# Sparse graph attention: pairs of row blocks share 13 gathered slots, and the neighbour search folds eight column ranges

## The edit

- A turn takes a pair of blocks (16 turns). The pair has one entry of 15 slots: the own row of the first block, 13 gathered ones, the own row of the second. The first block uses slots 0 to 8, the second 6 to 14, so three gathered slots are shared: a row that needs such a slot in the first block has it, else the second block's. A row that doesn't fit is flagged. The entries form a ring of three pairs, where it was one of four blocks.
- Keys: the columns are folded eightfold, so a block has one segment of 512 and one MAX8; 8 key matmuls, one of 128 columns that takes the diagonal out, and one for the column numbers. Each row's degree comes from the mask's own accumulation.
- VectorE searches at the end of a turn: two blocks a turn, three in turns 3, 5, 7 and 9; six blocks are searched ahead of the loop.
- The head has a third adjacency buffer (in the storage of `prod` and `gT`), and its copies are spread differently over ScalarE and VectorE. The biases are loaded to all rows; `b_proj` is added to x on VectorE in the head.
- The list of flagged rows is made ahead of turn 11, in one go, and has room for two sets of 128 rows, of 17 and 9 slots, as two more units at the end. The last two groups' feed-forward part uses other PSUM banks, and their residual is added on VectorE.

The core of the diff:

```diff
-SEG = 512
-RING = 2
 G = 4
 NG = NB // G
-RINGS = 4
-FIRST = 4
-TWICE = (5, 10, 15, 20)
-SEARCHED = NB - FIRST - len(TWICE)
 CHUNK = 8
 NCH = NB // CHUNK
-HALF = N // 2
-NSEG = HALF // SEG
+
+FOLD = 8
+QW = N // FOLD
+SEG = 512
+NSEG = QW // SEG
 VSEG = N // SEG
-SELF = 1
-S1 = SELF + 8
-S2 = SELF + 16
-COL1 = float(HALF + N - 1)
-COL2 = float(2 * N - 1)
+TOP = float(2 * N - 1)
+HIT = float(N)
+
+KEEP = 8
+W = 1 + KEEP
+T = 13
+SHARED = 2 * KEEP - T
+ALONE = T - KEEP
+ENTRY = T + 2
+RINGP = 3
+B_ROW = T + 1 - KEEP
...
+FIRST = 3
+THREE = (3, 5, 7, 9)
+SEARCHED = NP - FIRST - len(THREE) // 2
+LISTED = SEARCHED + 2
...
+        def adj_place(b):
+
+            if b == 2:
+                return third_adj, s_adj[2], 1
+            j = b if b < 2 else (b - 1) % 2
+            return adj_sb[:, j, :], s_adj[j], 1 if b < 2 else (b - 1 - j) // 2 + 1
+
...
+            load_adj(0)
...
+            sp.wait_ge(a_xn, 1)
+            load_adj(1)
+            load_adj(2)
             store_kv(0, 2)
...
+            for p in range(NP):
+                if 1 <= p < NP - 2:
+                    load_self(p + 2)
+                if p >= 7 and p % 2 == 1:
+                    store((p - 7) // 2)
+                for b in SOUGHT[p + 1]:
+                    load_adj(b)
...
+            def gather(p):
+                e = p % RINGP
+                pool.wait_ge(s_idx, 2 * p + 2)
+                wait_past(pool, s_pv, 2 * (p - RINGP + 1))
                 pool.nop(nofuse=True)
-                for s in range(8):
-                    gather_rows(slots[:, S1 * r + SELF + s, :], kv_dram[:, :], idx[:, r, s:s + 1], s_gather[r])
...
+            for p in range(LISTED + 1):
+                gather(p)
+
+            pool.wait_ge(s_vnum, 5)
             pool.wait_ge(s_mask, NB)
-            gather_rows(adj_sb[:, 0, :], adj[:, :], vrow[:, 0:1], s_vadj)
-            for r in range(2, G):
-                gather(NB - G + r, r)
+            for t in range(2):
+                gather_rows(adj_sb[:, t, :], adj[:, :], vload[:, t:t + 1], s_vadj[t])
             pool.wait_ge(s_q_stored, 16)
-            gather_rows(slots[:, RINGS * S1, :], kv_dram[:, :], vrow[:, 0:1], s_vload)
-            gather_rows(vq[:, 0, :], q_dram[:, :], vrow[:, 0:1], s_vload)
-            gather_rows(xs[:, NB, :], x[:, :], vrow[:, 0:1], s_vload)
-            pool.wait_ge(s_idx, NB + 1)
-            for s in range(16):
-                gather_rows(slots[:, RINGS * S1 + SELF + s, :], kv_dram[:, :], vidx[:, s:s + 1], s_vgather)
+            for t in range(2):
+                gather_rows(vq[:, t, :], q_dram[:, :], vload[:, t:t + 1], s_vload)
+                gather_rows(xs[:, NB + t, :], x[:, :], vload[:, t:t + 1], s_vload)
+            for p in range(LISTED + 1, NP):
+                gather(p)
...
+            for t in (0, 1):
+                row, n, first = V_ROW[t], (S0, S1)[t], (0, S0 - 1)[t]
+                gather_rows(v_slots[:, row, :], kv_dram[:, :], vload[:, t:t + 1], s_vgather[t])
+                for s in range(n - 1):
+                    gather_rows(v_slots[:, row + 1 + s, :], kv_dram[:, :], vidx[:, first + s:first + s + 1],
+                                s_vgather[t])
...
+            def make_mask(b):
+                j = b % 2
+                place, landed, times = adj_place(b)
+                act.wait_ge(landed, 16 * times)
+                wait_past(act, s_keys, NSEG * (b - 1))
+                act.activation(mask[:, j, :], place, ACT.Square,
+                               accum_out=degree[:, b:b + 1]).then_inc(s_mask, 1)
...
+            def share(p):
+
+                j = p % 2
+                dve.wait_ge(s_cand, NSEG * (2 * p + 2))
+                if NSEG > 1:
+                    dve.wait_ge(s_top, 2 * p + 2)
+                dve.tensor_copy(keys[:, p, KEEP:2 * KEEP], other_keys[:, j, ::-1]).then_inc(s_found, 1)
+                dve.wait_ge(s_found, 3 * p + 1)
+                mine, theirs = keys[:, p, ALONE:KEEP], keys[:, p, KEEP:KEEP + SHARED]
+                dve.scalar_tensor_tensor(out=spare[:, j, :], in0=mine, scalar=HIT, in1=theirs,
+                                         op0=ALU.is_lt, op1=ALU.mult).then_inc(s_found, 1)
+                dve.wait_ge(s_found, 3 * p + 2)
+                wait_past(dve, s_idx, 2 * (p - 1))
+                dve.tensor_tensor(shared_keys[:, j, :], mine, spare[:, j, :], ALU.max).then_inc(s_found, 1)
...
+            def search(b):
+
+                for i in range(NSEG):
+                    m = NSEG * b + i
+                    dve.wait_ge(s_keys, m + 1)
+                    dve.nop(nofuse=True)
+                    found = keys[:, b // 2, 0:KEEP] if b % 2 == 0 else other_keys[:, b // 2 % 2, :]
+                    dst = found if NSEG == 1 else cand[:, b % 2, 8 * i:8 * i + 8]
+                    dve.max(out=dst, in_=ps[:, KEYS + m % 2, :]).then_inc(s_cand, 1)
+                if NSEG > 1:
+                    dve.wait_ge(s_cand, NSEG * (b + 1))
+                    dve.max(out=found, in_=cand[:, b % 2, :]).then_inc(s_top, 1)
+
...
+            def turn(p):
+
+                blocks = SOUGHT[p]
+                for each in (head_sums, shut_empty, maximum, less_maximum):
+                    each(p)
+                if p + 1 < NP:
+                    products(p + 1)
+                if p % 2 == 1 and p >= 3:
+                    g = (p - 3) // 2
+                    scale_rows(g)
+                    normalise(g, group_rows(g))
+                weights(p)
+                weigh(p)
+                for b in blocks[0:1]:
+                    search(b)
+                    if b % 2 == 1:
+                        share(b // 2)
+                if p % 2 == 0 and p >= 2:
+                    g = (p - 2) // 2
+                    dve.wait_ge(s_x2, p)
+                    moments(g, group_rows(g))
+                for b in blocks[1:]:
+                    search(b)
+                    if b % 2 == 1:
+                        share(b // 2)
+
+            dve.wait_ge(s_mask, 3)
+            products(0)
+            for p in range(SEARCHED):
+                turn(p)
...
+            def find_keys(b):
...
+                for i in range(NSEG):
+                    m = NSEG * b + i
+                    bank = ps[:, KEYS + m % 2, :]
+                    wait_past(pe, s_cand, m - 1)
+                    for q in range(FOLD):
+                        pe.matmul(bank, ident_w[:, q, :], mask[:, b % 2, QW * q + SEG * i:QW * q + SEG * (i + 1)],
+                                  start=(q == 0), stop=False)
+                    q, c = P * b // QW, P * b % QW - SEG * i
+                    if 0 <= c < SEG:
+                        pe.matmul(bank[:, c:c + P], ident_w[:, q, :], minus[:, :], start=False, stop=False)
+                    pe.matmul(bank, key_ones[:, :], column_key[:, SEG * i:SEG * (i + 1)], start=False,
...
+            def turn(p):
+                blocks = SOUGHT[p]
+                even = p % 2 == 0
+                if p >= 1:
+                    sum_block(p - 1, 0)
+                    sum_block(p - 1, 1)
+                if p == SEARCHED:
+                    flag_sums()
+                    list_rows()
+                if even:
+                    if p >= 6:
+                        down((p - 6) // 2, (p - 6) // 2, range(2, G), True)
+                    if p >= 1:
+                        attention_out(p - 1)
+                    for b in blocks:
+                        find_keys(b)
+                    if p >= 4:
+                        up((p - 4) // 2)
+                else:
+                    for b in blocks[0:1]:
+                        find_keys(b)
+                    attention_out(p - 1)
+                    if p >= 5:
+                        down((p - 5) // 2, (p - 5) // 2, range(2), False)
+                    for b in blocks[1:]:
+                        find_keys(b)
+                    if p >= 3:
+                        transpose_rows((p - 3) // 2)
+                if p == LISTED - 1:
+                    v_keys()
+
+            def flag_sums():
...
+            sum_block(NP - 1, 0)
+            sum_block(NP - 1, 1)
+            attention_out(NP - 1)
+            pe.wait_ge(s_cand, ALL_KEYS + VKEYS)
+            up_late(6)
+            down(5, 5, range(2, G), True)
+            sum_block(V0, 0)
+            transpose_rows(7)
+            attention_out(V0)
+            up_late(7)
+            sum_block(V1, 0)
+            attention_out(V1)
+            pe.wait_ge(s_res, NG - 2)
+            down_late(6, RES, gT)
+            transpose_rows(LN_V, 2)
+            down_late(7, OWN, late_gT)
+            up_late(FF_V, 2)
+            pe.wait_ge(s_vsearch, 17)
+            pe.wait_ge(s_x2, NP + 2)
+            pe.matmul(check, ones[:, :], vstat[:, 8:9], start=True, stop=True).then_inc(s_vcheck_ps, 1)
+            down_late(FF_V, ATT, gT, 2)
```

More of the change, by code:

```diff
@@ L153, in graph_layer @@
         xnT = sb("xnT", [P, 2, G * P])
+        degree = sb("degree", [P, NB])
+        keys = sb("keys", [P, NP, 2 * KEEP])
```

(215 more changed lines are left out.)

1144 lines of the change are left out of this document (525 added, 619 removed).

## The program it belongs to

```python
qkv = layer_norm(x, g1, be1) @ w_qkv
q, k, v = split(qkv)                      # (n, heads, 16) each
scores = einsum('nhd,mhd->hnm', q, k) * SCALE
scores = where(adj != 0, scores, -inf)
out = einsum('hnm,mhd->nhd', softmax(scores), v).reshape(n, 128) @ w_proj + b_proj
x = x + out
h2 = layer_norm(x, g2, be2)
return x + gelu(h2 @ w1 + b1) @ w2 + b2   # 128 -> 512 -> 128
```

## Baseline

| | before |
|---|---|
| median of 3 runs | 461.86 us |
| the profiled execution's own time | 460.86 us |
| its span | 459.1 us |
| PE (TensorE matmul) busy | 329.0 us, 72% |
| DVE (VectorE) busy | 337.2 us, 73% |
| ACT (ScalarE) busy | 243.1 us, 53% |
| POOL (GpSimd) busy | 295.3 us, 64% |
| DMA | 103.40 MB, mean 225 GB/s |
| chain that ended last | PE 34%, DVE 24%, issue 15%, ACT 10%, DMA 8%, POOL 4% |

### Profiler output for the unedited kernel

The page is one execution under the profiler, slowest core; times in us unless marked ns, Lnnn a source line. Parts: engine busy times, 40 slices in busy tenths (PEclk is TensorE's granted clock), DMA queues, the critical chain, the costliest instruction groups (busy, mean ns, idle before and its releaser), DMA issues.

```text
span 459.1 us, 6188 instructions
## 1 busy us (share of the span) xinstructions
PE 329.0 (72%) x1811; PEld 229.7 (50%) x1811; DVE 337.2 (73%) x816; ACT 243.1 (53%) x375; POOL 295.3 (64%) x307
## 2 busy tenths in 40 slices
PE   0677855677767777789869788988666719599970
PEld 0555531555435553456437465555555616485750
DVE  7853556887698779968979997899999726969300
ACT  1536766554475545965696777666201531536420
POOL 7007477777777777777777777777778777760000
PEclk9989997887897889989999998999978958899996
DMA  8996998966798778976969897977231352310000
GB/s 225 390 302 218 336 356 330 350 234 242 255 398 295 257 253 288 361 264 232 359 229 402 315 330 252 335 232 208 77 82 42 91 201 77 87 50 0 24 23 10
DMA packets 45455, 103.40 MB, mean 225 GB/s; under 512 B 13241, under 2 KB 36037, under 8 KB 41204
## 3 DMA queue, kind: packets, MB, share of 16 engines
q1 hardware_dynamic: 25888, 81.79, 48.5%
q0 software_dynamic: 13344, 20.36, 14.8%
q10 hardware_dynamic: 6186, 0.81, 1.3%
HBM read 112.22 MB, written 8.45 MB: 263 GB/s over the span
## 4 chain that ended last, share of the span: by engine, by line
PE 34%; DVE 24%; issue 15%; ACT 10%; DMA 8%; POOL 4%; SPq 1%; DVEq 0%; POOLq 0%; ACTq 0%
PE ps L1283 13%; DVE cand L836 6%; DVE pv L998 5%; DMA adj_sb<-in_adj 5%; ACT mask L572 5%; PE ps L1316 5%; POOL slots L497 4%; PE ps L1231 3%; PE ps L1248 2%; ACT gT L660 2%; DMA adj_sb<-in_adj,vrow 2%; PE ps L1249 2%; PE ps L1250 2%; PE ps L1301 2%; DMA slots<-kv_table,idx 2%
## 5 line engine op out<-in xcount | busy, mean ns | idle before, releaser
L497 POOL DMA_INDIRECT slots<-kv_table,idx x256 | 257.5, 1006 | 84.3 <-issue 81.8
L1283 PE MATMUL ps<-ident,pv 128*128 128x128 f32 x610 | 92.5, 318 | 48.7 <-DVE pv L998 48.7
L572 ACT ACTIVATE mask<-adj_sb 128x4096 bf16<-128x4096 int32 x32 | 115.2, 3606 | 10.5 <-PE ps L1250 8.9
L1283 PEld LDWEIGHTS ps<-ident,pv 128*128 128x128 f32 x610 | 87.1, 228 | 59.8 <-issue 52.0
L836 DVE MAX8 cand<-ps 128x8 f32<-128x512 f32 x128 | 88.4, 694 | 34.8 <-PE ps L1250 34.0
L1248 PE MATMUL ps<-mask,ident 128*128 128x512 bf16 x128 | 51.4, 401 | 11.2 <-ACT mask L572 8.0
L1249 PE MATMUL ps<-mask,ident 128*128 128x512 bf16 x128 | 50.7, 396 | 0.0
L939 DVE TENSOR_TENSOR prod<-slots,ps 128x1152 f32<-128x1152 f32 (+1 forms) x33 | 45.8, 1387 | 6.5 <-DMA slots<-kv_table,idx 2.1
L1250 PE MATMUL ps<-column_key,key_ones 128*128 128x512 bf16 x128 | 49.9, 390 | 0.0
L998 DVE TENSOR_TENSOR pv<-slots,ps 128x1152 f32<-128x1152 f32 (+1 forms) x33 | 45.7, 1384 | 0.6
L945 DVE TENSOR_REDUCE sc<-prod 128x72 f32<-128x1152 f32 (+1 forms) x33 | 45.5, 1379 | 0.1
(11 more groups left out here) (160 smaller groups left out, 489.2 us busy)
## 6 DMA issues: line engine op xcount, KB each, us to landing
adj_sb<-in_adj SPq DMA_DIRECT2D x32, 2048.0 KB
slots<-kv_table SPq DMA_DIRECT2D x32, 128.0 KB
slots<-kv_table,idx POOLq DMA_INDIRECT x256
kv_table<-slots SPq DMA_DIRECT2D x3, 1024.0 KB, 4.6
xs<-in_x SPq DMA_DIRECT2D x4, 512.0 KB, 8.3
out_rows<-res SPq DMA_DIRECT2D x8, 256.0 KB
q_table<-qs SPq DMA_DIRECT2D x1, 2048.0 KB, 10.3
kv_table<-slots SPq DMA_DIRECT2D x2, 512.0 KB, 4.5
```

The costliest lines, as they stand in the source:

```text
L497: pool.indirect_dma_start(out=dst, out_offset=None, in_=table, in_offset=bass.IndirectOffsetOnAxis(ap=row.bitcast(U32), axis=0), bounds_ch ...
L572: act.activation(mask[:, j, :], adj_sb[:, j, :], ACT.Square).then_inc(s_mask, 1)
L1283: last = pe.matmul(ps[:, ATT, 0:P], pv[j][:, s, :], ident[:, :], start=(s == 0), stop=(s == n - 1))
```

## Expected

GpSimd's gathers bound the loop before; after, adjacency loads would limit eight turns at about 20 to 21 us. List near 290 us, remaining gathers to near 378, then 36 us to the end: about 414 us, range 398 to 434.

## On the chip

Change in run time: -9.4%.

The changed kernel takes 418.79 us (median of 4 runs, 417.36 to 420.07), the kernel before 462.18 us (4 runs, 461.05 to 463.57): a ratio of 0.906, 95% interval 0.902 to 0.910. The profiled executions have spans of 415.2 us and 459.1 us.

What follows compares the result with a forecast made beforehand.

Steps and rivals of the forecast that it cites:

- A gather costs 1.30 us of the queue, and fewer of them make the loop shorter.: Loop, GpSimd's queue: 1.29 us a gather with its gap; a pair falls from 20.5 to 16.7 us, the queue by about 46.
- The work taken from VectorE mostly lay beside the gathers.: Block searches: VectorE loses 96 of 128 MAX8 at 694 ns, 67 us that mostly lay beside the gathers.
- Eight turns would be held by the adjacency loads at 20 to 21 us, and the list would come near 290 us.: Loop: eight turns of 2.5 blocks limited by loads, not the queue's 16.7 us; last search and list near 290 us.
- TensorE, put at 18 to 19 us a turn: Loop: key matmuls, sums and feed-forward for a turn of two and a half blocks estimated at 18 to 19 us.
- The load term: Loop: adjacency bytes don't shrink, some 295 GB/s, one load 8.12 us; turns of 2.5 blocks take about 20 to 21 us.
- Behind the list: pair 13's gathers near 305 us, the lists' rows near 312, the last pairs near 345, the last gather near 378.: After the list near 290 us: times when pair 13's, the lists', the last pairs' and the 26 listed-row gathers end.
- 36 us from the last gather to the end.: Tail: 36 us after the last gather, where before some 47 us passed, since more feed-forward work is already done.
- The strongest way to be slower, a serial turn of 26 us.: Eleven searching turns: search, masks, keys and next gathers become a serial chain, 26 us each; end near 468 us; slower 0.03.

## Looking back

### Why the prediction was right, and where its steps missed

The prediction was 414 us, range 398 to 434; the kernel took 418.79 us. The main cause of the gain is that a pair of blocks, the work of one turn, takes 13 gathers of GpSimd's queue instead of 16, at 1.30 us each, and that the eightfold fold lets the other engines keep up with the shorter pace. Neither does it alone. With 16 unshared slots and the rest of the change in place the kernel took 468.8 us; with 13 slots and the columns folded into two it took 478.6 us, each in one run; before the change it took 461 to 462 us. Ahead of the first gather 6.5 us more came from the rearranged head, which no run took apart.

**A gather costs 1.30 us of the queue, and fewer of them make the loop shorter.** Right. The queue spent 1007 ns and a gap of 0.30 us on each. From the first gather to the list of flagged rows it issued 178 where it had issued 227, which is some 64 us less, and waited for row numbers for 10.3 us where it had waited 1.5. That stretch became 55.5 us shorter. With 16 slots the turns came 19.8 to 21.6 us apart, where 16 x 1.30 = 20.8.

**The work taken from VectorE mostly lay beside the gathers.** This step was half right. VectorE lost 52 us of busy time, and with 13 slots it now waits 42.6 us for gathered rows. But had the searches stayed in this order of work, the shorter queue would have been worth nothing: with the fold of two, VectorE was busy 355 us, waited 51.6 us between searches for keys, and GpSimd waited 62.5 us for it and for row numbers. Work beside a limit is free only until the limit moves.

**Eight turns would be held by the adjacency loads at 20 to 21 us, and the list would come near 290 us.** The list came at 286 us, but not for this reason. Turns 3 to 9 took 18.7 us on average, those that search two blocks 15.4 to 16.9 us, those that search three 19 to 22, and with half of each load left out they still took 18.5. With 13 slots the loads hardly held these turns: most of each was the queue's 13 gathers, 16.9 us a pair, and over the seven pairs from the fourth on GpSimd waited about 9 us for row numbers. TensorE, put at 18 to 19 us a turn, had about 13.5 (128.0 us busy in a stretch of 170, with turns of 17.9 us), which changed nothing in the sum. Leaving out half of each load brought the picks forward by 7.4 us and the end by 7.7 us, and 4.4 us of that came ahead of the first turn (70.7 us in place of 75.1).

The load term was mis-sized: it rested on 295 GB/s and on one load of 8.12 us, 2.5 of which are 20.3 us, while the stretch from 75 to 245 us showed 343 GB/s at a share of 0.92. The Trainium skill, "DMA: Bandwidth & Descriptors", section "Where 436 GB/s comes from", puts the HBM side's limit per core at about 358 GB/s; this stretch lies 4% under it, while two slices of 10 us in the head, with stores beside the loads, show 406 and 416 GB/s, so that by this trace the figure is no ceiling for a slice.

**Behind the list: pair 13's gathers near 305 us, the lists' rows near 312, the last pairs near 345, the last gather near 378.** Too late by 10 to 14 us each; measured 291, 299, 334 and 368 us. The step that failed is the first: it put pair 13's gathers behind the list, but GpSimd began them at 273 us, 13 us ahead of it. From there on the queue ran almost without a wait, as the sum had it.

**36 us from the last gather to the end.** Wrong: it was 47 us, as before the change. This term assumed that the last gather starts the tail. It doesn't: VectorE came to the second listed set's rows 15 us after its last gather was issued. From the list on the engines that compute set the time: VectorE with 14.6 us of search for the two listed sets and turns of 11.7 us (busy 36.3 of the 38 us from 330 to 368), and then TensorE with the last groups of the feed-forward part (busy 32.6 of the last 47 us, VectorE 21.3). With 12 slots in place of 13 and all loads, that is with 16 gathers fewer, the end came 126.7 us behind the list in place of 129.0. The two errors, the last gather forecast 10 us too late and the stretch behind it 11 us too short, cancel by luck; the total is better than its parts.

**The strongest way to be slower, a serial turn of 26 us.** It didn't happen with the fold of eight, where the longest turn up to 258 us took 22.3 us; with the fold of two the turns with three blocks took 27 to 32 us, and that kernel was slower than the one before the change.

### What to carry to other kernels

Where one queue is issued without a wait, count its items: here each item cost 1.30 us, and taking work off the other engines alone (the eightfold fold with 16 slots) brought nothing. Then ask what the next limit will be once the queue is shorter, and shorten that too in the same step: 13 slots without the fold took 478.6 us and the fold without shared slots 468.8, neither faster than the start's 461. The gain ends where the next limit stands, and it stood close: a fourth shared slot was worth 2.6 us, and 12.6 once the loads were halved. And split the time at the points where everything must have arrived, here the list that needs all searches: behind it other engines are the limit. The 7.4 us that half the loads gained ahead of the list came out as 7.7 at the end, while 16 gathers fewer left the stretch behind the list within 2.3 us of what it was.

### What the runs showed of the hardware

- The time of an indirect gather on GpSimd (1.00 us and a gap of 0.30) didn't depend on how busy the DMA engines were: it was the same at a share of 0.92 and at 0.67, with half of the loads left out. The Trainium skill, "DMA: Bandwidth & Descriptors", section "Issuing engine by pattern", names GpSimd as the engine for indirect transfers. In this kernel no other engine issued one. The price on the queue went by the count and not by the bytes: a gather of 128 rows of 1 KB took GpSimd 1007 ns, and one of 128 whole adjacency rows of 16 KB took 996 ns.
- When gathered rows land depends on what else the DMA engines carry: VectorE could use a pair's rows 3.9 to 6.4 us after the issue of its last gather with all adjacency loads, and 1.8 to 2.2 us after it with half of them left out (pairs 1 to 9).
- VectorE's product of 2304 elements a partition took 2554 ns where 1152 took 1354 before: doing two blocks at once saved 154 ns, some 6% of the two.
- TensorE's granted clock, which goes between 1.2 and 2.4 GHz, was 0.90 of full speed on average over 75 to 245 us in the changed kernel, and 0.79 with 16 slots, where TensorE was busy 112 us instead of 128 in that stretch. No run shows what the lower clock cost there.
